# Attention with a scanned gate and a mixture of experts: the copy and split of three turned probability tiles, two GpSimd weight pieces and one y moved in program order

## The diff under test

On ScalarE `pT_high(0)`, `(1)` and `(2)` go from the heads of units 2, 3 and 4 to the middle of unit 1, the end of unit 2 and the middle of unit 3. On VectorE `pT_low(0)` goes from unit 2 to unit 1 and `pT_low(2)` from unit 4 to unit 3, ahead of `z_low(0)`; `pT_low(1)` stays. On GpSimd the first low piece of O's weights goes behind three pieces of Q, K and V. The y of the second batch, its high and its low part, go from 5 M to 4 E on their engines. No work is added or taken away.

```diff
 COND_DVE_AT = {
-    1: (..., ("r0", 3, "V"), ("r1", 4, "M"), ("y", 5, "M")),
+    1: (..., ("r0", 3, "V"), ("r1", 4, "M"), ("y", 4, "E")),
 COND_ACT_AT = {
-    1: (("sxd", 0, "E"), ("sxn", 2, "M"), ("e1", 2, "E"), ("yhi", 5, "M")),
+    1: (("sxd", 0, "E"), ("sxn", 2, "M"), ("e1", 2, "E"), ("yhi", 4, "E")),
 COND_POOL_AT = {
-    1: (..., ("eukv", 2, "E"), ("num", 2, "E"), ("y_low", 5, "M")),
+    1: (..., ("eukv", 2, "E"), ("num", 2, "E"), ("y_low", 4, "E")),
 REFILL_POOL = (
-    ("o", 0, 0, 2, "E"),
-    ("o", 0, 1, 6, "E"),
     ("qk", 1, 0, 0, "M"),
     ("qk", 1, 1, 0, "M"),
     ("v", 1, 0, 0, "M"),
     ("qk", 1, 2, 3, "M"),
     ("v", 1, 1, 3, "M"),
     ("qk", 1, 3, 3, "E"),
+    ("o", 0, 0, 3, "E"),
+    ("o", 0, 1, 6, "E"),
@@ ScalarE
         for u in range(UNITS):
-            if u >= 2:
+            if u > 4:
                 pT_high(u - 2)
             exps(u)
+            if u == 1:
+                pT_high(0)
             if 1 <= h <= TT and i > 0:
                 v_high(i, h - 1)
             do(u, "M")
             if u + 2 < UNITS:
                 qk_high(u + 2)
+            if u == 3:
+                pT_high(2)
             if u >= 3:
                 z_high(u - 3)
             shares(u)
             if u < TT:
                 v_high(0, u)
+            if u == 2:
+                pT_high(1)
             do(u, "E")
@@ VectorE
             maxima(u)
             if 1 <= u <= TT:
                 v_low(0, u - 1)
-            if u >= 2:
+            if u == 3 or u > 4:
                 pT_low(u - 2)
             do(u, "M")
+            if u == 1:
+                pT_low(0)
             reciprocals(u)
             do(u, "V")
...
             if u + 2 < UNITS:
                 qk_low(u + 2)
+            if u == 3:
+                pT_low(2)
             if u >= 3:
                 z_low(u - 3)
             do(u, "E")
```

## The program it belongs to

```python
# cond: bidirectional scan over T of exp(f) and exp(f)*f, divided, times sigmoid(x) -> y   (B=4, T=256, C=256)
k, q, v = (einsum('ihd,bpd->biph', W, y) for W in (W_K, W_Q, W_V))          # 16 heads of 128
scores  = einsum('biph,biqh->biqp', k, q)                                    # causal mask
attn    = softmax(masked / sqrt(128))
z       = einsum('biqp,biph->biqh', attn, v)
x       = x + einsum('df,bqf->bqd', W_O, z_flat)
x       = x + top-2 mixture of 8 experts of a second cond of x
```

## Baseline

| | |
|---|---|
| median of 3 runs | 358.46 us (358.39 to 358.51) |
| the profiled execution, its own time | 358.29 us |
| its span | 356.5 us |
| TensorE busy, share of the span | 338.7 us, 95% |
| VectorE, ScalarE, GpSimd busy | 308.5, 251.7, 223.9 us |
| granted TensorE clock, mean | 1.0 of full |

### Profiler output for the unedited kernel

How to read it: one execution, slowest core, us unless ns; L and a number is a source line. 1 busy time by engine, 2 the same in 40 slices (tenths; PEclk the granted TensorE clock), 3 DMA queues, 4 the chain that set the end, 5 groups by cost and what they waited for, 6 DMA issues and landing times.

```text
span 356.5 us, 7425 instructions
## 1 busy us (share of the span) xinstructions
PE 338.7 (95%) x2396; PEld 314.8 (88%) x2396; DVE 308.5 (87%) x888; ACT 251.7 (71%) x685; POOL 223.9 (63%) x237
## 2 busy tenths in 40 slices
PE   0888799999999999999999999999999999999996
PEld 0777689999999999999999999999999989888885
DVE  4988998999999999999998998898756796879865
ACT  5879887989788969887968887888757856321000
POOL 5968887855946597878957996685863635211000
PEclk9999999999999999999999999999999999999999
DMA  4570008100000000013100022100000000000000
GB/s 152 201 235 5 0 2 297 60 4 2 2 0 3 1 2 2 1 61 119 47 13 3 2 60 120 60 2 0 3 0 3 2 0 3 0 0 31 30 31 29
DMA packets 4549, 14.14 MB, mean 40 GB/s; under 512 B 776, under 2 KB 1824, under 8 KB 3872
## 3 DMA queue, kind: packets, MB, share of 16 engines
q1 hardware_dynamic: 4368, 13.67, 11.4%
q10 hardware_dynamic: 144, 0.01, 0.0%
HBM read 12.61 MB, written 1.05 MB: 38 GB/s over the span
## 4 chain that ended last, share of the span: by engine, by line
PE 85%; DVE 7%; ACT 4%; issue 1%; DMA 1%; POOL 0%; DVEq 0%; POOLq 0%
PE psQK L1093 10%; PE psQK L1095 10%; PE psQK L1094 9%; PE psT L1163 6%; PE psO L1093 5%; PE psS L1093 5%; PE psO L1094 4%; PE psO L1095 4%; PE psV L1093 4%; PE psZ L1179 4%; PE psV L1094 4%; PE psV L1095 4%; PE psS L1095 4%; PE psS L1094 4%; PE psS L1148 2%; PE psZ L1181 2%
## 5 line engine op out<-in xcount | busy, mean ns | idle before, releaser
L433 POOL TENSOR_SCALAR prob<-prob,rsum 128x256 f32<-128x256 f32 x60 | 60.0, 999 | 45.0 <-DVE rsum L891 44.7
L658 ACT ACTIVATE prob<-prob,ntop 128x256 f32<-128x256 f32 (+1 forms) x128 | 57.2, 449 | 33.1 <-DVE ntop L883 32.8
L1093 PE MATMUL psQK<-y_hi,w_hi 128*128 128x256 f32 x256 | 73.0, 285 | 1.9 <-DVE y_lo L813 1.0
L1095 PE MATMUL psQK<-y_hi,w_lo 128*128 128x256 f32 x256 | 72.3, 282 | 0.0
L1094 PE MATMUL psQK<-y_lo,w_hi 128*128 128x256 f32 x256 | 72.2, 282 | 0.0
L439 POOL TENSOR_TENSOR z_lo<-z_lo,z_two 128x256 fp32r<-128x256 f32 x64 | 49.0, 766 | 25.9 <-DVE z_lo L909 25.7
L398 POOL TENSOR_TENSOR w_lo<-raw,w_hi 128x512 fp32r<-128x512 f32 x40 | 52.3, 1324 | 6.0 <-ACT w_hi L519 5.9
L1093 PEld LDWEIGHTS psQK<-y_hi,w_hi 128*128 128x128 f32 x256 | 48.7, 190 | 3.9 <-POOL w_lo L398 2.0
L1094 PEld LDWEIGHTS psQK<-y_lo,w_hi 128*128 128x128 f32 x256 | 48.8, 191 | 1.2
L895 DVE TENSOR_TENSOR qk<-psQK,qk 128x512 fp32r<-128x512 f32 x64 | 43.6, 682 | 6.7 <-ACT qk L646 6.2
L1095 PEld LDWEIGHTS psQK<-y_hi,w_lo 128*128 128x128 f32 x256 | 48.8, 191 | 0.0
(11 more groups left out here) (172 smaller groups left out, 1040.0 us busy)
## 6 DMA issues: line engine op xcount, KB each, us to landing
raw<-in_weights SPq DMA_DIRECT2D x5, 1024.0 KB, 6.5
raw<-in_weights SPq DMA_DIRECT2D x10, 512.0 KB, 4.3
out<-fT SPq DMA_DIRECT2D x8, 128.0 KB, 1.7
fT<-in_fT SPq DMA_DIRECT2D x2, 256.0 KB, 5.4
xT<-in_xT SPq DMA_DIRECT2D x2, 256.0 KB, 6.6
fT<-in_fT SPq DMA_DIRECT2D x1, 512.0 KB, 5.4
xT<-in_xT SPq DMA_DIRECT2D x1, 512.0 KB, 5.2
expert_b<-in_expert_b SPq DMA_DIRECT2D x2, 8.0 KB
```

What stands on the lines that cost most here:

```text
L433: pool.tensor_scalar(prob[:, k, P:3 * P], prob[:, k, P:3 * P], rsum[:, k, 1:2], None, ALU.mult).then_inc(shared, 1)
L658: ins = act.activation(prob[:, k, lo:hi], prob[:, k, lo:hi], ACT.Exp, scale=-1.0, bias=ntop[:, k, q:q + 1], accum_out=ssum[:, k, q:q + 1])
L1093: pe.matmul(out, ah, bh, start=first and k == 0, stop=False)
L1095: ins = pe.matmul(out, al, bh, start=False, stop=last and k == n - 1)
```

## On the chip

The edit cost 0.62% of the run time.

| | before | after |
|---|---|---|
| median | 358.46 us (7 runs, 358.38 to 358.79) | 360.31 us (7 runs, 360.09 to 362.01) |
| ratio | | 1.0062, 95% interval 1.0048 to 1.0075 |
| span of the profiled execution | 356.5 us | 358.6 us |
| TensorE, VectorE busy | 338.7, 308.5 us | 340.6, 310.1 us |

The kernel got slower by 1.85 us. In the profile after, the whole clockwork starts 0.25 us later than in the one before (the first scan of VectorE at 5.74 us in place of 5.49). It is to be taken off when times of the two profiles are compared.

What follows compares the result with a forecast made beforehand. From 26 to 48 us the order of ScalarE's and VectorE's work was taken to bind, not TensorE; the 2.7 us of waits aimed at nearly all return as others, and 358.46 + 0.1 gives about 358.5 us, range 357.6 to 359.1.

Steps and rivals of the forecast that it cites:

- y ahead of unit 5 makes V's low part come "0.1 later": Last step, at unit 5: v_low(1, 0), on which V's second projection waits, comes 0.1 us later.
- its copy ahead of the exponentials of unit 5: On VectorE and ScalarE: y ahead of maxima(5) makes exps(5) some 0.8 us later.
- the slower rival: Y, its copy and the O piece before unit 5's work: exps(5)'s 0.8 us in full, 359.3 us; slower by over 0.2%: chance 0.15.
- the first pieces of TensorE's lead given back to the low part of Q and K of unit 4: On TensorE: turn(1) comes 0.8 us sooner, but scores(4) needs qk_low(4), held at 33.1, so the 0.8 us is given back.
- Q and K of unit 6 some 1.2 us sooner: On TensorE: Q and K of unit 6 start about 1.2 us sooner, at 35.9.
- a wait for the low part of the first Z, at about 38.7: Before values(1): z_low(0) goes from 38.46 to about 38.7 us, and all TensorE's lead becomes a wait there.
- the second product with V was to come 0.2 us sooner: On TensorE: values(2) comes 0.2 us sooner, as the reciprocal ahead of it does.

## Looking back

### Why the prediction was wrong

The forecast was 358.5 us and no change. The main cause of the 1.85 us is that the two scans of VectorE at 45.3 us took 2.76 us in place of 1.27, since with the new places of y and of O's weight piece GpSimd had begun y's low part, 1.30 us long, 0.16 us before them. V's second projection of block 1 waits for what VectorE does right behind those scans, and TensorE never makes the time up again, as from there to 150 us it waits for nothing. That projection started 1.75 us later than before, counted from the first scan of each profile: 1.49 us from the scans' length, 0.26 us from their later start.

**The step that failed** is the one that said that y ahead of unit 5 makes V's low part come "0.1 later"; it came 1.75 us later. The step moved the order and the starts of operations and took every length from the kernel before. The scans' length was no constant. Putting y and its parts back to their old places in the changed kernel gave 358.67 us; keeping only y's low part on GpSimd off the scans, by an added wait, gave 359.34 us with the scans at 1.26 (and the next pair at 2.00 in place of 1.28, as GpSimd's work had moved there); and filling GpSimd's idle time with one 1.3 us operation in the kernel before, nothing else, made the scans 2.96 us long and the kernel 360.0 to 361.6 us.

**What slows a scan.** The scans that read their data from PSUM weren't slowed by GpSimd: this is VectorE, and below it GpSimd, in the kernel after.

```profile
26.83 0.68 DVE L783 TENSOR_TENSOR_SCAN tiles<-decay,psO 128x256 f32<-128x256 f32 x1
27.42 0.66 DVE L783 TENSOR_TENSOR_SCAN tiles<-decay,psZ 128x256 f32<-128x256 f32 x1
```

```profile
26.00 3.82 POOL L398 TENSOR_TENSOR w_lo<-raw,w_hi 128x512 fp32r<-128x512 f32 x3 [3.18 <-ACT w_hi L519]
```

The slow pair reads both `decay` and its data from SBUF. This is what the Trainium skill states in "SBUF — State Buffer", section "Who interferes with whom": a VectorE instruction with two inputs in SBUF contends with a GpSimd instruction that reads SBUF, one with at most one such input, outside VectorE's 2-port modes, does not, and "Issue order, not op shape, decides who blocks." The traces agree on the main rows: with y's low part 0.16 us ahead the scans lost 1.49 us, and in the kernel before, where the scans began 0.85 us ahead of it, they lost nothing and y's low part took 1.49 in place of 1.30 us. They don't agree everywhere. These are two pairs of scans of the kernel before:

```profile
49.34 1.28 DVE L774 TENSOR_TENSOR_SCAN tiles<-decay,tiles 128x256 f32<-128x256 f32 x2
...
126.28 2.31 DVE L777 TENSOR_TENSOR_SCAN tiles<-decay,tiles 128x256 f32<-128x256 f32 x2
```

And this is GpSimd at these times:

```profile
48.88 1.49 POOL L412 TENSOR_SCALAR tiles<-tiles 128x512 f32<-128x512 f32 x1
...
126.36 1.68 POOL L417 TENSOR_TENSOR tiles<-tiles 128x512 f32<-128x512 f32 x1
128.01 1.12 POOL L439 TENSOR_TENSOR z_lo<-z_lo,z_two 128x256 fp32r<-128x256 f32 x1
```

The TENSOR_SCALAR reads SBUF and was 0.46 us ahead, yet the first pair lost nothing; there the measurement decides.

The second pair shows that the trace of the kernel before already held the warning: eight of its pairs of such scans, from 91.73 us on, took 1.51 to 2.31 us, all with GpSimd at work under them, and the others 1.25 to 1.28. The length 1.27 us was never a constant, and the prediction could have seen it.

**Where the new y stood on VectorE and ScalarE** cost some as well: it moved the start of those scans by 0.42 us (39.58 in place of 39.16, counted from the first scan, with and without it). The prediction named the path, its copy ahead of the exponentials of unit 5, and had these 0.8 us late; they came 0.87 us later, 44.72 in place of 43.60 less the 0.25 of the start. What stands behind the scans was forecast 0.1 us later than in the kernel before; the scans alone began 0.26 us later, counted from the first scan.

**The O piece on GpSimd** was named only in the slower rival, with its length, 1.3 us, but no price of its own. It moves GpSimd 1.3 us back and so puts its work under the scans: beside the turned tiles alone it cost 0.48 us (358.67 against 358.19), and beside the new y 0.84 us (360.31 against 359.47).

**The turned tiles** came out as forecast: no gain. The prediction had the first pieces of TensorE's lead given back to the low part of Q and K of unit 4, Q and K of unit 6 some 1.2 us sooner (36.12 in place of 37.10, 1.23 with the start taken off), and all of that turned into a wait for the low part of the first Z, at about 38.7. That came at 39.02, which is 38.77 less the start, and TensorE waited 1.76 us for it. Alone, this part of the change took 358.19 us, 0.21 us under before, within the measurement's doubt (ratio 0.9984 to 1.0003).

**The half clock** was no part of the prediction, and one of its steps missed by it: the second product with V was to come 0.2 us sooner and came 0.65 us later, as TensorE ran from 41 to 44 us at 1.2 GHz. It didn't set the time. TensorE was done with its work ahead of V's projection at 47.2 us and waited 1.68 us more, and with y put back the clock fell just the same while the kernel took 358.67 us. The other executions agree. The profiled one of the kernel after has a mean granted clock of 0.995 over its span; of 27 executions of the kernel before 14 had 0.994 to 0.995 and 13 had 1.0, and the median of either group is 358.40 us; with y put back it was five against five, 358.66 and 358.68 us.

The prediction's rival for a slower kernel, 359.3 us if y, its copy and the O piece ahead of unit 5's work cost their 0.8 us in full, had its eye on the right place and the right pieces, and the wrong mechanism: it counted queues, not the length of what stood in them. The range ended at 359.1, as if no row could change its length.

**Still open:** which overlaps cost and how much. A GpSimd TENSOR_SCALAR that had begun 0.46 us ahead of a pair of scans cost nothing (48.88 and 49.34 us in the kernel before), and the same instruction begun 0.23 us ahead, at 152.46 us, went with a pair of 1.51 us. Wherever a GpSimd TENSOR_TENSOR began between 1.0 us before and 0.45 us after such a pair, in all eight kernels profiled, the pair took 1.67 to 2.96 us. Whether it is the kind of the GpSimd instruction or the moment at which it began that decides, no run tested.

### What to carry to other kernels

When a schedule is read by hand, list for each VectorE instruction with two SBUF inputs on the path what GpSimd would be doing as it starts; a length from the old trace holds only if that stays the same. Looking for the same instruction elsewhere in the old trace shows how much its length can vary. GpSimd's idle time right there was worth 1.6 us, so an operation that "fits in a gap" can be the dearest of all, and one moved back may hit the next scan. And when several moves are bundled, one of them can be harmless and the others not: here the experiments split the loss into about nothing for the turned tiles (-0.2, within the measurement's doubt), 0.5 for O and 1.3 for y, each beside the turned tiles, and 0.4 us more for having both.

### What the hardware showed that I had not expected

- One GpSimd operation of 1.3 us cost 1.69 us on VectorE, more than its own length: the next GpSimd operation got in between the two scans (y's low part at 45.71, after the added one at 44.37).
- TensorE's granted clock fell to half for about three microseconds in or after waits of 0.9 to 2.2 us in a stretch with many waits, but not in each kernel: with y_low held back the same wait of 1.78 us was followed by full clock in the profiled run, and so were one of 1.41 us with the turned tiles alone and one of 1.57 us with y alone. Ahead of a later wait it cost nothing (the changed kernel). At the last wait it cost about 1.5 us (361.46 us against 359.98 and 360.08 of the same kernel); with y alone, one run of four was likewise long, 361.18 us at a mean clock of 0.990, where the others took 359.70 to 359.97 us at 1.0. Two of the seven runs of the changed kernel took 361.64 and 362.01 us, at the same mean clock, 0.995, as the shorter ones; whether that was the same cause no profile shows.
